# A two-layer conv and mixture-of-experts block on one core: half-size first units, one pool of PSUM banks, hand-listed engine orders, a merged output product, and norms moved to ScalarE

## The edit

- **Units.** `UNITS` names them. Layer 0 now has five: image 0, image 1, images 2-3, 4-5 and 6-7; layer 1 four of two images. So there are 9 units. Operations of the two half units have 256 columns, or two tiles instead of four.
- **Orders.** `schedule()` and its tables are gone. Each engine has a string that lists its stages in order, played by `played`. `PE_ORDER` also gives for every stage the PSUM bank and the stage whose reading freed it (`U:5to0:0vi1`: the step's first product goes to bank 5 once tanh_o of unit 0 is read, the second to bank 0).
- **PSUM.** All eight banks are one pool; the DOWN products of several pairs can stand in different banks at once.
- **Output product.** `gated` is multiplied once, by `mix` (128 x 128: on the left the head sum with its mean taken off, on the right that times gamma and the output weights). ACT takes the squares of the left half with a sum along the row (`head_squares`), POOL makes the power, and DVE multiplies the right half by it and adds it to `rows` (`conv_rows`). POOL adds the constant part of the product beforehand (`add_constant`). Gone are stats_b, moments_b, norm_b, its turn, heads_z and the second product.
- **Norms.** For units 2 to 8 the a and e norms are done by ACT (`NORM_BY_SCALAR`; the high part too), DVE makes the shift and the low part. Before, ACT did a for units 4 to 7, e for 0 to 2, b for 3 and 4.
- **Sums.** `SUMS_BY_VECTOR = (0, 1)`: only the two half units' column scans are added by DVE, seven units' by POOL.
- **Gates.** The logits are fp32r products against high and low gate weights, added by DVE; one turn of the gates per unit instead of four; one DMA write per tile instead of one per unit. No cast of `best_at`.
- **Start.** Bias vectors are loaded from ACT's queue, after a first silu that loads its table; ACT makes `in_hi` straight from `in_raw`; the first pair's `up_lo` is made by DVE; layer 0's expert weights come in three loads.
- `hidden` holds 16 images (4 full steps of layer 1, as before), `silu_h` three steps instead of two. `Ahead` leaves out waits that an engine has already passed.

```diff
-UP_CHUNKS = ((0, 0, 4), (0, 4, 16), (1, 0, 8))
+UNITS = ((0, 0, 1), (0, 1, 1), (0, 2, 2), (0, 4, 2), (0, 6, 2), (1, 0, 2), (1, 2, 2), (1, 4, 2), (1, 6, 2))
+UP_CHUNKS = ((0, 0, 4), (0, 4, 10), (0, 10, 16), (1, 0, 8))
+SUMS_BY_VECTOR = (0, 1)
+LOW_BY_VECTOR = (0,)
+NORM_BY_SCALAR = {"a": (2, 3, 4, 5, 6, 7, 8), "e": (2, 3, 4, 5, 6, 7, 8)}
+SILUS, HIDDENS, WEIGHTED = 3, 16, 2
+PE_ORDER = """
+TA:0 vt:1 I:2 F:3 vt:4 O:5 sp:6 TA:7 I:0za0 F:1vc0 mx:2vi0 O:3tf0 GB:4vc1 TE:7za1 U:5to0:0vi1 U:2mc0:1tf1
...
-        UP = ctx.enter_context(nc.psum_tensor("UP", [P, 4, TOK], fp32))
-        DOWN = ctx.enter_context(nc.psum_tensor("DOWN", [P, TOK], fp32))
-        MA, MB, ME = (ctx.enter_context(nc.psum_tensor(n, [P, TOK], fp32)) for n in ("MA", "MB", "ME"))
+        psum = [ctx.enter_context(nc.psum_tensor(f"bank{i}", [P, TOK], fp32)) for i in range(8)]
...
+            def add_constant(u):
+                pool.wait_ge(s_norm["a"], u + 1)
+                pool.wait_ge(s_biases, layer(u) + 1)
+                r = unit_rows(u)
+                c = out_const[:, layer(u), :].unsqueeze(1).unsqueeze(1).broadcast_to([P, UNITS[u][2], HALF, D])
+                nc.gpsimd.tensor_tensor(r, r, c, ALU.add).then_inc(s_const_added, 1)
...
+            def head_squares(u):
+                act.wait_ge(s_heads, u + 1)
+                if u:
+                    act.wait_ge(s_rstd["b"], u)
+                for k in range(tiles_of(u)):
+                    last = nc.scalar.activation(squared[:, k, :], bank("GB", u)[:, k * P:k * P + D], ACT.Square,
+                                                accum_out=squares[:, k:k + 1])
+                last.then_inc(s_squares, 1)
...
+            def conv_rows(u):
+                dve.wait_ge(s_rstd["b"], u + 1)
+                dve.wait_ge(s_const_added, u + 1)
+                t = bank("GB", u)
+                for k in range(tiles_of(u)):
+                    r = row_tile(u, k)
+                    last = nc.vector.scalar_tensor_tensor(r, t[:, k * P + D:(k + 1) * P], rstd["b"][:, k:k + 1], r,
+                                                          ALU.mult, ALU.add)
+                last.then_inc(s_conv, 1)
...
+            def free(place):
+
+                if len(place) > 1:
+                    name = place[1:].rstrip("0123456789")
+                    pe.wait_ge(FREED[name], int(place[1 + len(name):]) + 1)
+                return psum[int(place[0])]
...
+            def heads(u, place):
+                pe.wait_ge(s_gated, u + 1)
+                pe.wait_ge(s_mix, layer(u) + 1)
+                t = free(place)
+                m = mix[:, layer(u), :, :].rearrange("p k d -> p (k d)")
+                for k in range(tiles_of(u)):
+                    last = nc.tensor.matmul(t[:, k * P:(k + 1) * P], gated[:, k * P:(k + 1) * P], m, start=True, stop=True)
+                last.then_inc(s_heads, 1)
```

More of the change, by code:

```diff
@@ L183, in pairs_split_at, with in_halves, pair_before_hidden @@
-def pairs_split_at(n):
-    return [p for p in range(PAIRS[0]) if n == min(SPLIT_FROM + SPLIT_STEP * p, BEFORE + 2 * p - SPLIT_LEAD)]
-def last_slot(u, j):
-    return u + 1 < UNITS and j == (SLOTS if u >= 0 else BEFORE) - 1
+def in_halves():
+    at, n = [], 0
+    for u, _ in STEP:
+        size = UNITS[u][2] * (1 + layer(u))
+        at.append((n, size))
+        n += size
+    return at
+HALVES = in_halves()
+def pair_before_hidden(n):
+    first, size = HALVES[n]
+    last = first + size - 1 - HIDDENS
+    if last < 0:
+        return None
+    m = next(m for m, (a, k) in enumerate(HALVES) if a <= last < a + k)
+    u, s = STEP[m]
+    return pairs_before(u) + s // 2
@@ new lines, in residents, with played @@
+def residents(u):
+    first, end = images(u)
+    return [v for v in range(SECOND) if images(v)[0] < end and images(v)[1] > first]
+def chunk(pair):
+    l, e = (0, 2 * pair) if pair < EXPERTS[0] // 2 else (1, 2 * pair - EXPERTS[0])
+    return next(c for c, (of, first, end) in enumerate(UP_CHUNKS) if of == l and first <= e < end)
+def played(order, stages):
+    count = {}
+    for word in order.split():
+        name, *places = word.split(":")
+        n = count.get(name, 0)
+        count[name] = n + 1
+        stages[name](n, *places)
@@ new lines, in banks_of, with __init__, wait_ge @@
+def banks_of(order):
+    count, found = {}, {}
+    for word in order.split():
+        name, *places = word.split(":")
+        n = count.get(name, 0)
+        count[name] = n + 1
+        found[name, n] = [int(place[0]) for place in places]
+    return found
+class Ahead:
+    def __init__(self, engine):
+        self.engine, self.seen = engine, {}
+    def wait_ge(self, signal, value):
+        if self.seen.get(signal.name, 0) < value:
+            self.seen[signal.name] = value
+            self.engine.wait_ge(signal, value)
@@ new lines, in conv_moments, with token_moments @@
+            def conv_moments(u):
+                if layer(u) == 0:
+                    c = next(c for c, (first, end) in enumerate(ROW_LOADS) if images(u)[0] < end)
+                    dve.wait_ge(s_x[c], 16)
+                else:
+                    dve.wait_ge(s_exit, residents(u)[-1] + 1)
+                make_moments("a", u, lambda k: row_tile(u, k), EPS_C)
+            def token_moments(u):
+                dve.wait_ge(s_conv, u + 1)
+                make_moments("e", u, lambda k: row_tile(u, k), EPS_T)
```

1622 lines of the change are left out of this document (732 added, 890 removed).

## The program it belongs to

```python
# conv of a layer, on the layer-normed x
feat = x @ in_w + in_b
inp, og, fg = jnp.split(feat, 3, axis=-1)
inp, og, lam = silu(inp), sigmoid(og), sigmoid(fg)
inp_o = jnp.einsum('...hd,...he->...hde', 1.0 - lam, inp)   # heads of 2 channels, E = 2
s_h = _bidir_scan(inp_f, lam_f)            # h_t = lam_t * h_{t-1} + inp_t, both directions, along height
s_w = ...                                  # the same along width
out = jnp.einsum('...hde,...hd->...he', state, og)
out = (out - mu) * jax.lax.rsqrt(var + EPS) * gamma + beta
return out @ out_w + out_b
# layer 0: 16 experts, top 2 of a softmax gate
hidden = jax.nn.silu(x @ w1[e]) * (x @ w2[e]); expert_out = hidden @ w3[e]   # 64 -> 128 -> 64
# layer 1: 8 experts, top 2
out += w_dense[:, e:e + 1] * (gelu(x @ W1[e] + b1[e]) @ W2[e] + b2[e])       # 64 -> 256 -> 64
```

## Baseline

| | |
|---|---|
| median of 3 runs | 314.5 us |
| profiled execution, span | 312.6 us |
| PE busy (matmul) | 242.4 us, 78%, 1058 records |
| DVE busy | 226.6 us, 72%, 604 |
| ACT busy | 155.1 us, 50%, 278 |
| POOL busy | 146.8 us, 47%, 181 |

### Its profile

One profiled execution on the slowest core, in us unless ns is written; L12 is line 12 of the kernel. 1 busy time (PEld: TensorE's weight loads), 2 busy tenths in 40 slices (PEclk: granted clock), 3 DMA queues, 4 the chain that ended last, 5 costly groups with the idle time before them and its releaser, 6 DMA issues. The chain is left out here.

```text
span 312.6 us, 3871 instructions
## 1 busy us (share of the span) xinstructions
PE 242.4 (78%) x1058; PEld 144.3 (46%) x1058; DVE 226.6 (72%) x604; ACT 155.1 (50%) x278; POOL 146.8 (47%) x181
## 2 busy tenths in 40 slices
PE   0629643987679949999979998667698859999873
PEld 0317532754346535555534664444445526645431
DVE  6498969848996837697999969977685797343222
ACT  1545281348423723464743767356757734646630
POOL 4114154565454714682557626855572564323112
PEclk9999999999968998999979999999999989999998
DMA  1597000029007760191009200000600330330700
GB/s 56 146 179 124 0 0 0 2 73 199 4 0 140 150 119 2 39 204 31 3 14 214 45 2 0 2 0 2 137 0 0 79 61 0 80 75 2 168 1 17
DMA packets 18544, 18.51 MB, mean 59 GB/s; under 512 B 5350, under 2 KB 12284, under 8 KB 18524
## 3 DMA queue, kind: packets, MB, share of 16 engines
q1 hardware_dynamic: 18524, 18.28, 28.6%
HBM read 17.56 MB, written 0.72 MB: 58 GB/s over the span
## 5 line engine op out<-in xcount | busy, mean ns | idle before, releaser
L1112 PE MATMUL UP<-tok_z,up_hi 128*128 128x512 f32 x192 | 86.2, 449 | 8.9 <-DVE hidden L1030 8.7
L614 POOL TENSOR_TENSOR total<-total,weighted 128x512 f32<-128x512 f32 x40 | 52.8, 1320 | 83.0 <-DVE weighted L1054 50.0
L1268 PE MATMUL DOWN<-hidden,down 128*64 128x512 f32 x256 | 68.6, 636 | 15.6 <-DVE total L1056 8.6
L1113 PE MATMUL UP<-tok_z,up_lo 128*128 128x512 f32 x192 | 78.3, 408 | 0.0
L761 ACT ACTIVATE silu_h<-UP 128x512 f32<-128x512 f32 x64 | 38.3, 598 | 59.9 <-PE UP L1113 51.1
L1112 PEld LDWEIGHTS UP<-tok_z,up_hi 128*128 128x128 f32 x192 | 37.9, 198 | 48.1 <-issue 16.8
L1030 DVE TENSOR_TENSOR hidden<-silu_h,UP 128x512 f32<-128x512 f32 x64 | 42.6, 676 | 7.2 <-ACT silu_h L761 5.6
L1113 PEld LDWEIGHTS UP<-tok_z,up_lo 128*128 128x128 f32 x192 | 38.1, 199 | 5.7
L1268 PEld LDWEIGHTS DOWN<-hidden,down 128*64 128x64 f32 x256 | 15.0, 137 | 41.6 <-issue 35.9
L766 ACT ACTIVATE hidden<-UP,expert_bias 128x512 f32<-128x512 f32 x32 | 21.8, 681 | 15.6 <-PE UP L1113 15.4
L1054 DVE TENSOR_TENSOR weighted<-DOWN,gates_b 128x512 f32<-128x512 f32 x28 | 19.2, 686 | 5.4 <-PE DOWN L1268 5.3
(11 more groups left out here) (132 smaller groups left out, 414.7 us busy)
## 6 DMA issues: line engine op xcount, KB each, us to landing
gates_b<-gates_dram SPq DMA_DIRECT2D x6, 1024.0 KB, 9.8
gates_b<-gates_dram SPq DMA_DIRECT2D x8, 512.0 KB, 6.3
up_raw<-in_L_ffn_w_dram SPq DMA_DIRECT2D x4, 384.0 KB, 7.3
gates_b<-gates_dram SPq DMA_DIRECT2D x2, 768.0 KB, 9.6
up_raw<-in_L_ffn_W_dram SPq DMA_DIRECT2D x2, 512.0 KB, 6.6
up_raw<-in_L_ffn_w_dram SPq DMA_DIRECT2D x4, 128.0 KB, 2.8
down<-in_L_ffn_w_dram SPq DMA_DIRECT2D x1, 512.0 KB, 8.1
down<-in_L_ffn_W_dram SPq DMA_DIRECT2D x1, 512.0 KB, 5.7
```

The lines of the kernel that those rows point to most:

```text
L614: nc.gpsimd.tensor_tensor(t, t, weighted[:, q % 2, :], ALU.add).then_inc(s_sum, 1)
L1112: nc.tensor.matmul(dst, hi, z, start=True, stop=False)
L1113: return nc.tensor.matmul(dst, lo, z, start=False, stop=True)
L1268: last = nc.tensor.matmul(DOWN[k * D:(k + 1) * D, :], w, hidden[:, (2 * q + k) % 4, j, :], start=(j == 0), stop=(j == chunks - 1))
```

## Measured

Run time went down by 16.9%.

The changed kernel takes 262.1 us (median of 4 runs, 261.54 to 262.96) against 315.1 for the kernel before in the same session (4 runs, 313.48 to 317.8). The ratio is 0.831, with a 95% interval of 0.825 to 0.837: 17% faster. 265 us with a range of 249 to 286 was predicted. Some runs of a kernel stand over 1.5% above its fastest; medians here are of all runs, ratios and intervals are of the others alone.

The account below looks back on a forecast made before the run. DVE's work up to the last layer-0 step and PE's work behind it were taken as the bounds; 23 (start) + 150 (layer-0 stage) + 90.5 (rest) = 263.5 us profiled, so 265 us, range 249 to 286.

Parts of the forecast that it names:

- The start: Stretch ahead of the first expert product: about 18.5 us of DVE work, that product at 23 us, 31 us earlier.
- DVE's work up to the last `hidden`: DVE's busy work in start and layer-0 stage: 15.9 us less, from 170.7 to 154.8 us.
- Shifts and spreads: Small norm instructions added to DVE: some 24 of two to four columns, 2.9 us.
- Output multiply-adds: Conv output on DVE: 20 multiply-adds of 128x64 out of PSUM at 0.16, 3.2 us, replacing one add of 2.1.
- Column sums: DVE's sums in the first two stages: four at 7.8 us become two of half size at 2.0, saving 5.8.
- Preparation: DVE's in_wide copies, the cast behind them and a memset go: -3 us, within -1.5 and -4.
- POOL beside DVE: Added POOL work of 13.3 us slows DVE through their shared ports: +2.3 us on DVE, far bound 13.3.
- the first rival: POOL's port lock at full price: 11 us more DVE work, 277 us in all; chance 0.13.
- The share, 91%: DVE's busy share in the layer-0 stage, taken from today's densest stretch: 136.3 us of work takes 150.
- the third rival: Better fit: DVE 95% busy in layer 0, 7 more idle us regained in layer 1, 251 us; chance 0.12.
- The layer-1 stage and the end: Time behind the last layer-0 step, PE the layer-1 limit: 12.2 us less, from 102.7 to 90.5.
- Rival 4: Slower than before: each unit waits for its gates, laid bare nine times, +77 us, 342 us; chance 0.03.

Follow-up runs that it names:

- short_adds: Changed kernel with POOL's 47 pair adds cut to 8 columns, the rest of those sums left out: 245.1 us.
- norms_dve: Changed kernel with the norms of all units made by DVE and only the high part by ACT, the shifts gone: 271.7 us.
- before_short_adds: Kernel before with POOL's 40 sums of two weighted pairs cut to 8 of 512 columns: 302.6 us.
- before_norms: Kernel before with a norms from unit 2 and all e norms by ACT, column sums on DVE for unit 0 only: ratio 1.001.
- sums_dve: Changed kernel with the column sums of units 2, 3 and 4 moved from POOL back to DVE: 263.0 us.

## Afterwards

### Why the prediction was right, point by point

The total was 3 us off, but two steps behind it were each off by some 10 us, in opposite directions: DVE's work at the forecast share came to 10.7 us more, the better share gave 8.8 back. The start was 1.2 us late and the part behind the layer-0 stage 5.3 short. The direction and the mechanism were right; that the total came out so close is luck.

**What bounds the kernel.** Right for the first part: DVE's work over its share sets it. short_adds and norms_dve show it for the changed kernel, and before_short_adds for the kernel before, where before_norms shows that less work can also be lost in a lower share. That PE sets the second part was read from its busy time and no experiment tests it; in short_adds that part fell by 4.9 us with 0.9 less of PE's work, so PE was not its only limit.

**The start.** 23 us was predicted; it is 24.2, with 18.59 us of DVE work against 18.5. The timeline of PE in the changed kernel, which answers to the earlier trace rows:

```profile
23.00 0.69 PE L1063 MATMUL bank<-ident,parts_e 128*128 128x128 f32 x2 [7.13 <-DVE parts_e L906]
24.20 0.55 PE L1059 MATMUL bank<-tok_z,up_hi 128*128 128x256 f32 x1 [0.52 <-issue]
```

**DVE's work up to the last `hidden`: 154.8 predicted, 164.7 measured.** This is the step that failed. The sums of records over the two stretches, before and after, show which terms. Neighbouring records overlap, so that they add up to 194.5 and 191.3 us against 170.7 and 164.7 busy, and the terms below don't add up to the 9.9 us:
- *Shifts and spreads.* "some 24 instructions of two to four columns at between 0.09 and 0.2", 2.9 us. Measured: 24 instructions, 10.9 us, of which the ten shifts are 7.6. The price came from a bn_aggr, which has one input; a shift has two in SBUF. +8.0.
- *Half-size norms left on DVE.* Booked at 2.0; norm and cast of four came to 5.8. In the e norm of unit 1, at 44 to 47 us, beside POOL's instructions, a norm record takes 1.26 and the cast 1.24, where the least are 0.30 and 0.23. +3.8. The norms taken away were 11.4, as booked.
- *Output multiply-adds.* 5.5 us for 20 against 3.2 booked, so 0.27 each as a record and not 0.16: +2.3. In busy time, in which the 3.2 was priced, they are 4.3, so +1.1. What they replaced was 10.1 in records and 7.5 in busy time, against 8.0 booked.
- *Column sums.* They left as booked (5.8), but sums_dve shows that this was worth nothing that can be told: most of it comes back to DVE as blocked time.
- *Scans.* 35.3 to 38.8 us for the same columns in 28 pieces instead of 24; half-size `hidden` another +2.1, and the low parts +1.9. The first two, 5.6 us, stand against 3 for halves and 2.3 for the lock.
- *Preparation.* In_wide and what hangs on it, the cast of best_at, a memset, and less for margin and pick: -8.3 instead of -3, of which logits, gate parts and `in_lo` give back 4.0 that wasn't booked.

**POOL beside DVE, +2.3.** Mis-sized. I put all of today's loss "at some 25 us at most" and took 9% of it. In the runs the pair sums alone cost DVE 11.7 us before and 15.2 after, a rise of 3.5, though they have the same columns (33 full and 14 half ones against 40); that more DVE work lies beside each in a denser kernel is argued, not shown. The shifts come on top only in part, since 3.1 of their 7.6 us stand in the 15.2. What the rest of POOL's work costs DVE no run shows. DVE's work rose over the sum by 9.9 us, near the 11 of the first rival (0.13), but no run gives all of it to the lock.

**The share, 91%.** Mis-sized too: 96.3%. "The share of the densest stretch" was taken as the ceiling of the new kernel; it was only what the old orders, banks and buffers allowed together. It is not an effect of lengthened records, since with the pair sums cut it is still 94.6%. This was the third rival, at 0.12. Either error alone would have stood out: DVE's real work at 91% gives 24.2 + 146.1 / 0.91 = 184.7 for the stage's end and some 271 us in all, the forecast work at 96.3% gives 165.6 and some 252. Of the mechanism it is shown that the changed kernel needs the third silu buffer (92.2% without it) and PE's lead (93.6% where it is held to three steps). What raised the share from 82 to 92% is not taken apart: new orders, free banks, smaller units and the merged product came together there. The waits before say only what went: 8.2 us for gates, 5.6 for silu, 5.3 for the pair's product in the one DOWN bank, 4.2 for the head sums.

**The layer-1 stage and the end, 90.5 predicted, 85.2 measured.** PE's work fell by 8.1 against 7.2: the mix products take 1.2 us per unit where 1.25 was taken.

```profile
L1121 PE MATMUL bank<-mix,gated 128*128 128x128 f32 x64 | 9.6, 293 | 1.5 <-DVE gated L958 1.4
```

PE's idle time fell by 9.4, of which I had booked 4 + 1. DVE's wait for a gate broadcast is still there, 8.1 us at one place, but PE no longer shares it. The timeline of DVE in the changed kernel:

```profile
250.19 0.75 DVE L1027 SCALAR_TENSOR_TENSOR total<-bank,expert_bias,gates_b 128x512 f32<-128x512 f32 x1 [8.13 <-DMA gates_b<-gates_dram]
```

and a window of it that ends behind this wait:

```profile
240.00:252.80 12.80, 12.73 (x55) 6.72 (x53) 3.44 (x6) 9.30 (x16) 4.24 (x4) 1.00 0.49 105
```

PE is busy 12.73 of 12.80 us, most of it while DVE waits: it writes products of further steps and pairs into other banks. Rival 4 did not come: the waits on gates_b in the changed kernel are fewer than those of the earlier trace rows.

```profile
DMA gates_b<-gates_dram: 8.6, 2
```

**ACT and POOL.** 166.8 us, below the 172 to 183 predicted, and 162.6 (160). The 32 squares came to 13.2 us, near the lower bound of 12.

### What to carry to other kernels

When an engine is busy 80 to 90% and none is full, ask first how far its producers can run ahead: here 37 of 51 us were idle time that went and 14 were work, and taking one buffer away again cost 10.6 us; work moved to other engines in the kernel before brought nothing. List the waits of that engine by what ended them before you name the cause. Between VectorE and GpSimd, moving six sums with both operands in SBUF brought nothing that could be told; price each such VectorE instruction by what GpSimd does beside it and not by its columns. Fourteen tiny ones put on GpSimd, behind what they depend on, took 7.8 us off VectorE and at most 2.7 off the time. When a forecast is a work divided by a share, say for both what would make them err, since their errors can cancel and the total then proves neither.
